# Two first-block masks moved from GpSimd to VectorE, the last keys' parts taken earlier, and the context turned at other steps

## What was changed

Masks 4 and 5 of the first block are made on VectorE, between the first maxima; GpSimd makes 6 and 7 only, and the waits count accordingly. ScalarE takes the last keys' high parts ahead of the first feature sum, and values 3 and 4 between the two sums. VectorE takes the last keys' low parts ahead of the second maximum. The two turns of the context go from steps 3 and 7 of a block's third unit to steps 2 and 5.

```diff
@@ -51,7 +51,7 @@
 SHIFT_STEP = 8
-CT_AT = {(2, 3): 0, (2, 7): 1}
+CT_AT = {(2, 2): 0, (2, 5): 1}
 WO_AT = {(2, 11): 0, (3, 1): 1}
 QT_AT = {(3, 5): 0, (3, 11): 1}
 QP_AT = {(4, 1): 0, (4, 11): 1}
@@ -60,6 +60,9 @@
 MASK_DVE = [(1, 0), (2, 3), (2, 6), (3, 2), (3, 7), (4, 3), (4, 7), (5, 3)]
 LOAD_AT = [0, 0, 1, 2, 2, 3, 4, 4]
+
+
+FIRST_DVE = 6
@@ -152,7 +155,7 @@
 def masks_dve(k, i):
-    return min(i + 1, TT) if k == 0 else PAIRS * k - TT + i + 1
+    return min(i + 1, FIRST_DVE) if k == 0 else PAIRS * (k - 1) + FIRST_DVE + i + 1
 def gnn_kernel(nc, x, adj, nodemask, h_target, ln1_scale, ln1_bias, Wq, bq, Wk, bk, Wv, bv, Wo, bo,
@@ -331,10 +334,9 @@
         def mask_ready(eng, k, h):
+            eng.wait_ge(mask_dve, masks_dve(k, h * TT + TT - 1))
             if k == 0 and h == 1:
-                eng.wait_ge(mask_pool, TT)
-            else:
-                eng.wait_ge(mask_dve, masks_dve(k, h * TT + TT - 1))
+                eng.wait_ge(mask_pool, PAIRS - FIRST_DVE)
         def masks_free(eng, k):
@@ -863,8 +865,8 @@
                         act.wait_ge(ctx_done, n - SLOTS + 1)
                     elif n == 0:
-                        act.wait_ge(mask_dve, TT)
-                        act.wait_ge(mask_pool, TT)
+                        act.wait_ge(mask_dve, FIRST_DVE)
+                        act.wait_ge(mask_pool, PAIRS - FIRST_DVE)
                     nc.scalar.activation(prob[:, n % SLOTS, :], score[n % 2][:, :], ACT.Exp).then_inc(exp_done, 1)
                 def job_here(*job):
@@ -981,10 +983,12 @@
                     target_deviation(k)
                 nc.scalar.activation(warm_c, eps_c, ACT.Exp).then_inc(act_link, 1)
                 high_values(2)
+                high_parts(4)
                 feature_sum(0)
-                high_parts(4)
+                high_values(3)
+                high_values(4)
                 feature_sum(1)
-                for i in range(3, NT // 2):
+                for i in range(5, NT // 2):
                     high_values(i)
                 negated(0)
                 row_out(0)
@@ -1263,9 +1267,12 @@
                     make_mask(0, i)
                 maxima(0)
                 low_values(2)
+                low_parts(4)
                 maxima(1)
-                low_parts(4)
-                for e in range(2, RAMP + 1):
+                make_mask(0, 4)
+                maxima(2)
+                make_mask(0, 5)
+                for e in range(3, RAMP + 1):
                     maxima(e)
                 for e in range(RAMP + 1, RAMP + FILL):
                     maxima(e)
@@ -1444,7 +1451,7 @@
                 nc.gpsimd.memset(v_sb[:, :, :, 2 * HD:VS], 1.0).then_inc(zeroed, 1)
                 nc.gpsimd.memset(shift[:, :, :], 0.0).then_inc(zeroed, 1)
                 nc.gpsimd.memset(mean_v[:, :, 2 * HD:VS], 1.0).then_inc(mean_done, 1)
-                for i in range(TT, PAIRS):
+                for i in range(FIRST_DVE, PAIRS):
                     make_mask(i)
                 for i in range(V_DVE, NT // 2):
                     low_values(i)
```

## What the kernel has to compute

```python
h = relu(_layernorm(x))
hs, ht = layer_norm(h) * nodemask, layer_norm(h_target) * nodemask    # (2048, 256)
q = (ht @ Wq + bq) / sqrt(32); k = hs @ Wk + bk; v = hs @ Wv + bv      # 8 heads of 32
logits = einsum("thd,shd->hts", q, k)
probs = softmax(where(adj != 0, logits, -1e30))
ht = ht + einsum("hts,shd->thd", probs, v) @ Wo + bo
ht = layer_norm(ht) * nodemask
out = x + ht + gelu(ht @ W1) @ W2                                      # W1 256x1024, W2 1024x256
```

## Baseline

| what | before |
|---|---|
| median time | 699.66 us |
| the profiled execution: time, span | 699.08 us, 697.3 us |
| busy: TensorE, VectorE, GpSimd, ScalarE | 94%, 82%, 78%, 68% of the span |
| granted TensorE clock, 60 to 62 us, 63.5 to 66 us, 66 to 68 us, 69.5 to 72 us | 1.00, 0.50, 0.50, 1.00 |
| TensorE waits between 90 and 640 us: on VectorE's maxima | 10.5 us in 15 waits |
| a mask of 128 x 1024 on GpSimd; two of them on VectorE from `prob` | 3.63 us; 1.28 us |

### Its profile

One profiled execution on the slowest core, in us unless ns is written; L12 is line 12 of the kernel. 1 busy time (PEld: TensorE's weight loads), 2 busy tenths in 40 slices (PEclk: granted clock), 3 DMA queues, 4 the chain that ended last, 5 costly groups with the idle time before them and its releaser, 6 DMA issues. The chain is left out here.

```text
span 697.3 us, 20306 instructions
## 1 busy us (share of the span) xinstructions
PE 658.4 (94%) x8326; PEld 472.3 (68%) x8326; DVE 570.9 (82%) x944; ACT 477.6 (68%) x916; POOL 540.9 (78%) x506
## 2 busy tenths in 40 slices
PE   4998999999999999999999999999999899899998
PEld 4565666666776677677766766777777567557767
DVE  5985899989999889999898698989867888575661
ACT  4774666666778748677786586778856788867550
POOL 3687789889999957899999678999967777461430
PEclk9998999999999999999999999999999999999999
DMA  8835501123001011120010112012000000000001
GB/s 289 270 74 151 172 31 40 55 66 103 2 2 33 2 62 62 55 85 2 3 32 32 54 40 78 17 46 78 2 2 3 1 2 3 1 1 31 24 17 53
DMA packets 20796, 36.21 MB, mean 52 GB/s; under 512 B 2752, under 2 KB 13280, under 8 KB 20704
## 3 DMA queue, kind: packets, MB, share of 16 engines
q1 hardware_dynamic: 20704, 34.92, 16.1%
HBM read 26.49 MB, written 2.10 MB: 41 GB/s over the span
## 5 line engine op out<-in xcount | busy, mean ns | idle before, releaser
L1374 POOL TENSOR_TENSOR prob_lo<-prob 128x512 f16<-128x512 f32 x382 | 436.6, 1167 | 70.2 <-ACT prob L868 69.5
L868 ACT ACTIVATE prob<-score 128x512 f32<-128x512 f32 x512 | 304.2, 597 | 146.3 <-PE score L458 138.9
L458 PE MATMUL early<-kT,qT 96*128 96x512 f16 x512 | 193.0, 382 | 13.8 <-DVE half_max L1168 13.4
L458 PE MATMUL score<-nidentb,mask_nat 128*128 128x128 bf16 x2048 | 199.4, 220 | 4.1 <-ACT qT L885 1.9
L458 PEld LDWEIGHTS ctx<-v_sb,prob 128*128 128x128 bf16 x2048 | 158.9, 98 | 59.6 <-ACT raw L890 11.1
L458 PE MATMUL score<-qT,kT 97*128 97x512 f16 x512 | 196.4, 384 | 0.0
L1168 DVE CUSTOM_DVE_ANT_0 early<-early,mask_nat,half_max 128x1024 f32<-128x1024 f32 x128 | 163.4, 1286 | 38.3 <-PE early L458 33.0
L458 PE MATMUL ctx<-v_sb,prob 128*128 128x65 f16 x2048 | 191.4, 193 | 1.3 <-ACT raw L890 0.9
L458 PE MATMUL ctx<-v_sb,prob_lo 128*128 128x65 f16 x2048 | 190.4, 193 | 0.0
L1168 DVE CUSTOM_DVE_ANT_0 early<-early,mask_nat 128x1024 f32<-128x1024 f32 x128 | 157.1, 1229 | 26.2 <-PE early L458 24.3
L458 PEld LDWEIGHTS ctx<-v_sb,prob_lo 128*128 128x128 f16 x2048 | 142.6, 97 | 49.6 <-issue 4.0
(11 more groups left out here) (165 smaller groups left out, 628.7 us busy)
## 6 DMA issues: line engine op xcount, KB each, us to landing
adj_in<-in_adj SPq DMA_DIRECT2D x26, 512.0 KB, 3.8
qT<-q_stage SPq DMA_DIRECT2D x48, 64.0 KB, 2.0
kT<-mask_nat SPq DMA_DIRECT2D x48, 64.0 KB, 2.0
raw<-in_x SPq DMA_DIRECT2D x4, 512.0 KB, 5.3
tgt<-in_L_gnn_h_target SPq DMA_DIRECT2D x4, 512.0 KB, 11.9
prob<-in_adj SPq DMA_DIRECT2D x4, 512.0 KB, 10.4
nT<-in_L_gnn_W SPq DMA_DIRECT2D x2, 1024.0 KB, 7.2
mask_nat<-in_x SPq DMA_DIRECT2D x1, 2048.0 KB, 8.7
```

Of the source, the lines that this page charges most:

```text
L458: return nc.tensor.matmul(dst, w, m, start=start, stop=stop, **more)
L868: nc.scalar.activation(prob[:, n % SLOTS, :], score[n % 2][:, :], ACT.Exp).then_inc(exp_done, 1)
L1374: nc.gpsimd.tensor_tensor(prob_lo[:, n % SLOTS, :], prob[:, n % SLOTS, :], prob_hi(n % SLOTS), ALU.subtract).then_inc(lo_sem["pool"], 1)
```

## A guess before measuring

TensorE was taken as the bound almost everywhere (94% busy), so only its idle time removed counts. 1.1 us from the preparation and 2.3 us from the context turns, about 3.4 us, gave 696.3 us, range 693.6 to 698.8.

## Measured

The kernel needs nearly the same time, 0.43% less.

The kernel after takes 696.10 us (median of 5 runs, 695.60 to 697.41), against 699.39 us for the kernel before (699.24 to 699.98): a ratio of 0.9957, 95% interval 0.9946 to 0.9969, or 3.3 us less. (The 699.66 us given ahead of the prediction is the median of the first three of the same five runs of the kernel before.)

The account below looks back on a forecast made before the run.

Parts of the forecast that it names:

- The handover: End of the preparation: with two masks moved to VectorE the fifth maximum starts near 54 us; gain 1.1 us.
- The eighth maximum: End of the preparation: this maximum, which releases the first shift row, ends about 1.1 us sooner.
- The earlier key parts and values release nothing: Preparation: the earlier key parts alone release nothing, since TensorE is packed there; no gain counted.
- The turns gain 2.3 us: Context turn in three blocks: 2.1 to 2.6 us of 3.1 us of waits gained, 2.3 in the sum.
- the wait of the shift row vanishes in three blocks: Context turn: the 1.05 us wait for ScalarE's copy, once in each of three blocks, vanishes; 3.1 us in all.
- the second block takes back most of its own 1.05 us: Second block: VectorE is late soon after (low part 4.46 us, wait 1.39 us), so most gain there may be lost.
- The clock: Behind the preparation: less idle time may shorten TensorE's half-clock stretch, about 62 to 69 us; up to 3 us, one in five.

Follow-up runs that it names:

- the fillers: The kernel before with pairs of matmuls added behind each of the last four early pairs of the preparation and behind the first shift row; 697.21 us, ratio 0.9971.

## Review

### Why the time came out as forecast although one term was wrong

The forecast was 696.3 us, and 696.1 us was measured. It was the sum of two terms, 1.1 us from the first block's masks and 2.3 us from the turns. Neither the second term nor what made up for it was as forecast.

**The main cause.** The kernel is faster because GpSimd makes two masks fewer while VectorE's maxima, and behind them TensorE's early scores, wait for them. Counted from TensorE's first early pair, that starts the transposed scores 1.34 us sooner. It also leaves TensorE less idle just ahead of them (busy for 4.25 instead of 3.60 of the 6 us from 56 to 62 us), and in the profiled execution its granted clock stays at 1.00 where it had been 0.50 (2.4 and 1.2 GHz) up to 69 us, which is another 2.73 us. Two runs show it from both sides. With matmuls added into TensorE's gaps and nothing else changed, the clock stayed at 1.00 and the kernel took 697.2 us instead of 699.3, although its scores started later. With the two masks moved alone the kernel took 695.6 or 695.8 us in the two executions whose mean clock was 1.000, and 697.9 to 698.4 us in the six with 0.995; its median was 698.0 us. The one of the six that was profiled had the half clock in the preparation (about 1.6 us) and once more in the fourth block (0.8 us). So the earlier scores come in every profiled execution with the masks moved, and the kept clock only in some: the less idle TensorE makes it possible and does not assure it.

**The handover: right.** Forecast was 1.1 us sooner, limited by the values that fill TensorE and not by VectorE's 3.78 us of idle time. Measured are 1.34 us, from TensorE's first early pair to its first transposed scores (20.92 us before, 19.58 after), and the masks alone give 1.14 of them (19.78 us). The eighth maximum, whose end was forecast 1.1 us sooner, is read out 1.20 us sooner on the same count. From the start of the span the profiled executions show only 0.49 us (61.69 and 61.20 us), as the one after reached the first early pair 0.71 us later, which no run ties to the change.

**The earlier key parts and values release nothing: right.** With that order alone the kernel took 699.33 us beside 699.39. On top of the masks it adds 0.2 us to the handover.

**The turns gain 2.3 us: the step that failed.** It was said that the wait of the shift row vanishes in three blocks, and that the second block takes back most of its own 1.05 us because VectorE is late there. The wait did vanish, and the third and fourth blocks gained 1.29 and 1.23 us. But the second block did not end near zero; it lost 2.88 us. With only the turns changed it lost 1.65 us as well, and the kernel took 698.6 us. The forecast let VectorE take back at most what the vanished wait gave, and had no half clock there. The two waits of the second block, 1.05 us and 1.39 us, became one of 2.77 us, in which the clock fell, and TensorE worked at half clock until about 248 us. The waits together grew by only 0.33 us; the rest of the loss goes with some 5.8 us of work at half rate, which by an estimate from these rows costs up to half of them, 2.9 us. Over all three blocks the turns cost 0.36 us in the profiled execution, instead of the 2.3 us gained by the forecast. The best runs agree: 695.4 us with the turns put back, 695.6 us with them.

**The clock: in the forecast as a chance of one in five, up to 3 us, and outside the sum.** It came, with 2.73 us. This is what filled the hole that the turns left, so the agreement of the sum is partly luck. The size of the term was right; its chance was too low, since shorter gaps were just what the masks' term forecast, and even where the clock still fell with the masks moved, the half-clock stretch ended at about 66 us instead of 69 and 1.1 us were gained. The whole 2.73 us are still not certain: the runs of the kernel after lie at 695.6 to 696.1 us (mean clock 0.995, in the profiled one all of it the second block's fall) and at 697.4 us (0.993, so the clock is low for some 3 us more; whether in the preparation or in the fourth block is not shown).

**Why VectorE was late in the second block.** Both inputs of the low part are in SBUF and GpSimd works through low parts of its own without a pause; the row took 4.45 us instead of about 1. With four row statistics of VectorE taken one unit earlier it took 1.32 us, TensorE's wait was gone, and the kernel took 691.75 us, so the turns' gain is there once this row is out of the way. The Trainium skill (SBUF — State Buffer, Who interferes with whom) says that a VectorE instruction with two SBUF inputs contends with a GpSimd instruction that reads SBUF, over a pair of ports that is an exclusive lock. The long row fits that, as both engines were at low parts, but the 4.45 us are longer than four of GpSimd's instructions at 1.04 us, so a hold by one such instruction does not explain it. Why it needs the statistics beside it stays open: in the new place they stand ahead of low parts too, with GpSimd busy all the time, and those rows take 0.67 and 1.01 us. The run shows that moving them takes the hold away, not which meeting of the two engines makes it.

### What to carry to other kernels

When two short waits of TensorE stand close together, ask what they do when one is removed: the other may swallow its time and become one pause (here 2.77 us) in which the clock falls, and the half-rate work behind it (here 5 to 6 us) costs more than the wait did. Look at the granted clock in windows along the whole span and not only at its mean: 0.995 was one long fall in the second block with the whole change, and two short ones, in the preparation and in the fourth block, with the turns put back. A change of one or two microseconds in a place like this should be judged by several executions sorted by their mean clock, as the same program may have the fall in one and not in the next.

### What the runs showed of the hardware that had not been expected

The fall of the clock is not a fixed property of a program. With the two masks moved alone, ten executions gave mean clocks of 1.000, 0.998, 0.997 and 0.995, at 695.6 to 698.4 us. In the kernel before, TensorE was busy for 1.13 us of 58 to 60 us and 0.80 us of 60 to 62 us before its clock fell; with the fillers it was busy for 1.83 us of 60 to 62 us and 1.74 us of 62 to 64 us, and the clock stayed. The Trainium skill (TensorE: Matmul & The Clock Gate, What's actually happening) says that the clock passes at half or full rate by how busy the engine has been recently, and these rows agree. They do not make a rule for the single execution, as the fourth block shows next.

In the fourth block, in unit 28, TensorE waits 0.80 us for a maximum and then 0.97 us for ScalarE's exponential in every kernel. In the profiled executions with the masks alone, with the turns back and with the statistics earlier the clock falls to 0.50 there for some 3 us, and they lose 0.8 us in that unit; in those of the kernel before, the kernel after and the one with the fillers it stays at 1.00 behind the same two waits. The windows of the kernel before there:

```profile
542.00:544.00 2.00, 1.20 (x22) 0.75 (x19) 2.00 (x4) 1.95 (x4) 0.94 (x1) 1.00 0.00 0
544.00:546.00 2.00, 1.03 (x17) 0.67 (x15) 2.00 (x4) 1.99 (x3) 0.12 (x1) 1.00 0.00 0
546.00:548.00 2.00, 2.00 (x33) 1.52 (x32) 0.54 (x3) 1.48 (x3) 2.00 (x3) 1.00 0.00 0
```

With the turns back TensorE was busy for 1.20 and 1.03 us of the two stretches of 2 us as well, and the clock fell. What decides between the two stays open.

A row of VectorE can be lengthened sixfold without any wait being listed for it: 4.45 us against 0.69 us for the same instruction elsewhere. It shows in the length of the row, and the wait that the profile names is TensorE's, on the maximum behind it.
